# A sixteen-point Hadamard transform of weight tiles: fp32 matmuls in place of GpSimd's additions

**Trace summary.** One profiled execution on the slowest core, in us unless ns is written; L12 is line 12 of the kernel. 1 busy time (PEld: TensorE's weight loads), 2 busy tenths in 40 slices (PEclk: granted clock), 3 DMA queues, 4 the chain that ended last, 5 costly groups with the idle time before them and its releaser, 6 DMA issues. The chain is left out here.

```text
span 424.1 us, 5809 instructions; the slowest of 8 cores (417.5 to 424.1 us)
## 1 busy us (share of the span) xinstructions
PE 335.0 (79%) x2028; PEld 274.4 (65%) x2028; DVE 316.9 (75%) x458; ACT 190.3 (45%) x352; POOL 235.1 (55%) x235
## 2 busy tenths in 40 slices
PE   0686999487696997939787679986859289999995
PEld 0586877265474765727676469754548189999993
DVE  3649979999989999999969692399983737443424
ACT  2554554227143274322663174644324247665641
POOL 4345467846888369993656381575410327556540
PEclk9969899979698899977989696987759689999999
DMA  7982140100602600510370001400019405654101
GB/s 212 310 225 79 61 80 0 49 2 25 173 2 61 197 38 2 149 49 2 99 100 2 0 17 49 164 7 2 2 30 287 154 2 164 212 194 129 56 20 49
DMA packets 35077, 36.65 MB, mean 86 GB/s; under 512 B 4456, under 2 KB 22632, under 8 KB 35048
## 3 DMA queue, kind: packets, MB, share of 16 engines
q1 hardware_dynamic: 32648, 34.42, 26.7%
q0 software_dynamic: 2400, 1.87, 2.9%
HBM read 32.67 MB, written 4.92 MB: 89 GB/s over the span
## 5 line engine op out<-in xcount | busy, mean ns | idle before, releaser
L1054 PE MATMUL pj<-xt_hi,w_hi 128*128 128x256 f32 (+4 forms) x240 | 94.7, 394 | 15.9 <-ACT dt_heads L672 5.4
L1055 PE MATMUL pj<-xt_lo,w_hi 128*128 128x256 f32 (+4 forms) x240 | 86.2, 359 | 0.0
L1056 PE MATMUL pj<-xt_hi,w_lo 128*128 128x256 f32 (+4 forms) x240 | 85.8, 358 | 0.0
L1054 PEld LDWEIGHTS pj<-xt_hi,w_hi 128*128 128x128 f32 (+1 forms) x240 | 50.1, 209 | 25.6 <-issue 13.8
L640 ACT ACTIVATE raw<-pj 128x512 f32<-128x512 f32 (+1 forms) x46 | 23.4, 509 | 87.0 <-PE pj L1056 86.7
L1055 PEld LDWEIGHTS pj<-xt_lo,w_hi 128*128 128x128 f32 (+1 forms) x240 | 50.1, 209 | 8.1 <-issue 3.2
L1056 PEld LDWEIGHTS pj<-xt_hi,w_lo 128*128 128x128 f32 (+1 forms) x240 | 49.5, 206 | 6.2 <-issue 0.2
L844 DVE SCALAR_TENSOR_TENSOR odd_blocks<-raw,scan_vectors,odd_blocks 128x512 f32<-128x512 f32 x54 | 51.9, 1021 | 0.1
L844 DVE SCALAR_TENSOR_TENSOR even_blocks<-raw,scan_vectors,even_blocks 128x256 f32<-128x256 f32 (+1 forms) x84 | 50.5, 662 | 0.2
L1136 PE MATMUL st_ps<-x_weighted,b_rows 128*128 128x512 f32 x56 | 32.1, 703 | 17.4 <-DVE x_weighted L906 16.9
L458 POOL COPY raw<-halo 128x3 f32<-128x3 f32 x45 | 17.7, 394 | 43.1 <-DVE even_blocks L844 26.2
(11 more groups left out here) (224 smaller groups left out, 838.4 us busy)
## 6 DMA issues: line engine op xcount, KB each, us to landing
gu_w_raw<-in_w_gate SPq DMA_DIRECT2D x16, 256.0 KB, 3.1
gu_w_raw<-in_w_up SPq DMA_DIRECT2D x16, 256.0 KB, 3.8
dn_w_raw<-rotated_dram SPq DMA_DIRECT2D x16, 256.0 KB, 2.7
u_tiles<-in_u SPq DMA_DIRECT2D x3, 1024.0 KB, 10.3
odd_blocks<-in_w_in SPq DMA_DIRECT2D x10, 256.0 KB, 11.2
y<-in_w_down SPq DMA_DIRECT2D x2, 1024.0 KB, 10.1
rotated<-in_w_down SPq DMA_DIRECT2D x2, 1024.0 KB, 11.4
rotated_dram<-y SPq DMA_DIRECT2D x2, 1024.0 KB, 5.5
```

The costliest lines, as they stand in the source:

```text
L1054: nc.tensor.matmul(dst, w_hi[:, n, k, 0:m], hi[:, k], start=(k == 0), stop=False)
L1055: nc.tensor.matmul(dst, w_hi[:, n, k, 0:m], lo[:, k], start=False, stop=False)
L1056: ins = nc.tensor.matmul(dst, w_lo[:, n, k, 0:m], hi[:, k], start=False, stop=(k == KD - 1))
```

**Timings so far.**

- median of 3 runs: 426.2 us (425.62 to 427.25)
- the profiled execution: 425.92 us
- its span, slowest core: 424.1 us (417.5 to 424.1 over the cores)
- TensorE matmul / weight load busy: 335.0 us (79%) / 274.4 us (65%)
- VectorE busy: 316.9 us (75%)
- ScalarE busy: 190.3 us (45%)
- GpSimd busy: 235.1 us (55%)
- granted TensorE clock, slowest core: 0.891 of full speed

**Computes.**

```python
x = x + attn(_layernorm(x), ...)      # a Mamba-2 block: in_proj, conv, scan, gate, out_proj
x = x + ffn(_layernorm(x), ...)
# ffn:
x = fwht(x * SU_ug) / SCALE                       # over 512
x = silu(x @ W_gate.T * ...) * (x @ W_up.T * ...)
x = fwht(x * SU_dp) / SCALE                       # over 2048 = 16 tiles of 128
x = x @ W_down.T * (Wscale_dp * SCALE)
```

**Change tried.** The rows of W_down are laid out so that partition p holds rows 16p to 16p+15 (before: partition p holds row p of each of the sixteen tiles). Row 128n + a then lies in partition 8n + a // 16, so sixteen-point transforms across n act across partitions only, among those with the same p mod 8. Each is one fp32 matmul with a 128 x 128 matrix: the Hadamard sign of the two tile indices where p mod 8 agrees, zero elsewhere. VectorE makes that matrix once from the identity and the 128-point Hadamard matrix, in three operations. Sixteen matmuls of 128 x 512 write t_ps; ScalarE copies each back to SBUF. Loads and stores move four rows per partition, contiguous. GpSimd's additions are gone, and had32 is loaded earlier.

```diff
+ROT_CHUNKS = 4
+ROT_ROWS = NI // ROT_CHUNKS
+LOW = P // NI
+ROT_SLOTS = {(1, i): n for n, i in enumerate((1, 3, 5, 7, 9))}
+ROT_SLOTS |= {(2, i): 5 + n for n, i in enumerate((1, 3, 5, 7, 9))}
+ROT_SLOTS |= {(3, i): 10 + n for n, i in enumerate((1, 3, 5, 7, 9))}
+ROT_SLOTS |= {(4, 1): 15}
...
-            wd, ro = (w.rearrange("(n p) c -> p n c", p=P) for w in (a["w_down"], rotd))
+            wd, ro = (w.rearrange("(p b) c -> p b c", b=NI) for w in (a["w_down"], rotd))
...
             load_rot(0)
             load_rot(1)
             load_u(2)
             sp.dma_start(fv[:], a["c_ffn_vecs"]).then_inc(fv_in, 16)
-            sp.dma_start(had32[:], a["c_had"]).then_inc(fv_in, 16)
+            load_rot(2)
             load_u(3)
+            store_rot(0)
             load_u(4)
...
         @block.gpsimd
-            def rotate(n):
...
-                nc.gpsimd.tensor_tensor(d4[:, :, minus, :], s4[:, :, 0, :], s4[:, :, 1, :],
-                                        ALU.subtract if minus else ALU.add).then_inc(rot_step, 1)
...
-                    elif 0 < b < NBK:
-                        for _ in range(2 if i in (4, 5, 8) else 1):
-                            if rotated < all_steps:
-                                rotate(rotated)
-                                rotated += 1
...
         @block.scalar
+            def take_rotated(b, i):
+                if (b, i) in ROT_SLOTS:
+                    n = ROT_SLOTS[b, i]
+                    act.wait_ge(rot_ps, n + 1)
+                    nc.scalar.activation(rot[n // ROT_ROWS][:, n % ROT_ROWS, :], t_ps[:], ACT.Copy).then_inc(rot_done, 1)
...
         @block.vector
+            chain.link(dve, nc.vector.tensor_reduce(same_low[:], ident[:].rearrange("p (n a) -> p a n", a=LOW), AXIS.X, ALU.add))
+            chain.link(dve, nc.vector.tensor_tensor(signed_low[:], same_low[:], had32[:, 0:LOW], ALU.mult))
+            nc.vector.tensor_tensor(tile_had[:].rearrange("p (n a) -> p n a", a=LOW), had32[:].rearrange("p (n a) -> p n a", a=LOW),
+                                    signed_low[:].unsqueeze(1).broadcast_to([P, NI, LOW]), ALU.mult).then_inc(tile_had_ready, 1)
...
         @block.tensor
+                    pe.wait_ge(rot_done, sum(slot < (b - 1, 2 * (k + 1)) for slot in ROT_SLOTS))
...
+            def rotate(b, i):
+
+                n = ROT_SLOTS[b, i]
+                if n == 0:
+                    pe.wait_ge(tile_had_ready, 1)
+                if n % ROT_ROWS == 0:
+                    c = n // ROT_ROWS
+                    pe.wait_ge(rot_in[c % 3], 16 * (c // 3 + 1))
+                if n:
+                    pe.wait_ge(rot_done, n)
+                pe.wait_ge(xt_lo_done, KD * (b + 1) + min(i // 2, KD))
+                nc.tensor.matmul(t_ps[:], tile_had[:], rot[n // ROT_ROWS][:, n % ROT_ROWS, :], start=True, stop=True).then_inc(rot_ps, 1)
```

More of the change, by code:

```diff
@@ L17 @@
 ALU = mybir.AluOpType
+AXIS = mybir.AxisListType
 P = 128
@@ L82 @@
 GU_RAW, DN_RAW = 6, 3
[L83 to L86, removed]
+ROT_CHUNKS = 4
[5 more added lines that the diff above has]
+ROT_SLOTS |= {(4, 1): 15}
+assert len(ROT_SLOTS) == NI
 def r32(ap):
@@ L229, in scan_phase @@
         rot_mem = sb("rotated", [P, TI, OWN])
-        rot = [m[:].rearrange("p t c -> p (t c)").rearrange("p (n c) -> p n c", c=RC) for m in (y, rot_mem, z)]
-        assert NI * RC == TI * OWN
+        rot = [m[:].rearrange("p t c -> p (t c)").rearrange("p (b c) -> p b c", c=DM) for m in (z, rot_mem, y, z)]
+        assert ROT_ROWS * DM == TI * OWN
+        same_low = sb("same_low", [P, LOW])
+        signed_low = sb("signed_low", [P, LOW])
+        tile_had = sb("tile_hadamard", [P, P])
         dr = rot_mem[:].rearrange("p t c -> p (t c)").bitcast(BF16).rearrange("p (k r c) -> p k r c", k=2, r=GRP)
@@ L285, in scan_phase @@
         skip_ready, skip_added = sem("skip_ready"), sem("skip_added")
-        rot_in, rot_step, rot_out = [sem(f"rot_in{i}") for i in range(2)], sem("rot_step"), sem("rot_out")
+        rot_in, rot_out = [sem(f"rot_in{i}") for i in range(3)], sem("rot_out")
+        tile_had_ready, rot_ps, rot_done = sem("tile_had_ready"), sem("rot_ps"), sem("rot_done")
         dve_chain, pool_chain = sem("dve_chain"), sem("pool_chain")
@@ L350, in _ @@
                     sp.dma_start(mask[:], a["c_mask"]).then_inc(consts_in, 16)
+                    sp.dma_start(had32[:], a["c_had"]).then_inc(consts_in, 16)
                     load_u(1)
@@ L353, in _ @@
             sp.dma_start(scanmask[:], a["c_scanmask"]).then_inc(mask_in, 16)
-            wd, ro = (w.rearrange("(n p) c -> p n c", p=P) for w in (a["w_down"], rotd))
+            wd, ro = (w.rearrange("(p b) c -> p b c", b=NI) for w in (a["w_down"], rotd))
             def load_rot(c):
-                sp.dma_start(rot[c % 2], wd[:, :, c * RC:(c + 1) * RC]).then_inc(rot_in[c % 2], 16)
+                sp.dma_start(rot[c], wd[:, c * ROT_ROWS:(c + 1) * ROT_ROWS]).then_inc(rot_in[c % 3], 16)
             def store_rot(c):
-                sp.wait_ge(rot_step, ROT_STEPS * (c + 1))
-                sp.dma_start(ro[:, :, c * RC:(c + 1) * RC], rot[c % 2]).then_inc(rot_out, 16)
+                sp.wait_ge(rot_done, ROT_ROWS * (c + 1))
+                sp.dma_start(ro[:, c * ROT_ROWS:(c + 1) * ROT_ROWS], rot[c]).then_inc(rot_out, 16)
             def load_z(i):
@@ L369, in _ @@
             sp.dma_start(fv[:], a["c_ffn_vecs"]).then_inc(fv_in, 16)
-            sp.dma_start(had32[:], a["c_had"]).then_inc(fv_in, 16)
+            load_rot(2)
             load_u(3)
+            store_rot(0)
             load_u(4)
[L373 to L385, removed]
+            sp.wait_ge(rot_out, 16)
+            load_rot(3)
+            store_rot(1)
+            sp.wait_ge(xnt_ps, KD * NBK)
+            load_z(0)
+            sp.wait_ge(rot_out, 16 * 2)
+            store_rot(2)
+            sp.wait_ge(rot_out, 16 * 3)
+            load_z(1)
+            store_rot(3)
             sp.wait_ge(setup, SETUP)
@@ L417, in _ @@
                         sp.dma_start(o_raw[:, i * HALF:(i + 1) * HALF], ov[:, i * HALF:(i + 1) * HALF]).then_inc(o_in[i], 16)
-            sp.wait_ge(fv_in, 32)
+            sp.wait_ge(fv_in, 16)
             sp.wait_ge(rot_out, 16 * ROT_CHUNKS)
@@ L506, in _ @@
             low_weights(2)
-            rotated, all_steps = 0, ROT_CHUNKS * ROT_STEPS
             for i in range(2):
@@ L536, in _ @@
                         pool.dma_start(dl[:, i], src.unsqueeze(1).broadcast_to([P, GRP, src.shape[1]])).then_inc(setup, 16)
-                    elif 0 < b < NBK:
-                        for _ in range(2 if i in (4, 5, 8) else 1):
-                            if rotated < all_steps:
-                                rotate(rotated)
-                                rotated += 1
                     if b == NBK - 1 and i == 8:
-                        pool.wait_ge(rot_out, 16 * ROT_CHUNKS)
+                        pool.wait_ge(rot_out, 16 * 2)
                         src = a["c_dr"]
@@ L554, in _ @@
                         own_decays()
-            assert rotated == all_steps
             pool.wait_ge(xnt_ps, KD * (NBK + 1))
@@ L692, in _ @@
                         high_part(b + 1, i // 2 - 1)
+                    take_rotated(b, i)
                     if i == 9:
@@ L726, in copy_z @@
             def copy_z(t):
-                act.wait_ge(rot_step, ROT_CHUNKS * ROT_STEPS)
+                act.wait_ge(rot_out, 16 * ROT_CHUNKS)
                 act.wait_ge(z_done, t + 1)
@@ L920, in _ @@
             nc.vector.tensor_scalar(aneg_row, aneg_row, -1.0, None, ALU.mult).then_inc(a_ready, 1)
-            dve.wait_ge(consts_in, 2 * 16)
+            dve.wait_ge(consts_in, 3 * 16)
             dve.wait_ge(zeroed, N_ZERO)
@@ L924, in _ @@
             apply(1)
+            dve.wait_ge(ident_in, 16)
+            chain.link(dve, nc.vector.tensor_reduce(same_low[:], ident[:].rearrange("p (n a) -> p a n", a=LOW), AXIS.X, ALU.add))
+            chain.link(dve, nc.vector.tensor_tensor(signed_low[:], same_low[:], had32[:, 0:LOW], ALU.mult))
+            nc.vector.tensor_tensor(tile_had[:].rearrange("p (n a) -> p n a", a=LOW), had32[:].rearrange("p (n a) -> p n a", a=LOW),
+                                    signed_low[:].unsqueeze(1).broadcast_to([P, NI, LOW]), ALU.mult).then_inc(tile_had_ready, 1)
             for b in range(NBK):
@@ L1147, in _ @@
                         if b == 0:
-                            pe.wait_ge(consts_in, 2 * 16)
+                            pe.wait_ge(consts_in, 3 * 16)
                             pe.wait_ge(zeroed, N_ZERO)
@@ L1165, in _ @@
                         decay_sums(b)
+                    if (b, i) in ROT_SLOTS:
+                        rotate(b, i)
             b, last = NBK, len(TILES[NBK])
@@ L1205, in _ @@
             pe.wait_ge(setup, SETUP)
+            pe.wait_ge(rot_done, NI)
             pe.wait_ge(ee_ready, 1)
```

**After the run.** The kernel now needs 7.3% less time.

The changed kernel takes 394.82 us (median of 9 runs, 393.90 to 396.34), against 426.21 us before (10 runs): a ratio of 0.9274, 95% interval 0.9255 to 0.9293. The profiled execution took 396.05 us, its slowest core 394.3 us.

What follows compares the result with a forecast made beforehand. The prediction took VectorE as the limit of the three 512-token blocks before, TensorE after. Removed waits of 27.2 us less 15.7 us of matmuls gave 11.5, less 3 for ties, stated as 8.7: 417.5 us, range 409 to 426.

Steps and rivals of the forecast that it cites:

- VectorE is held up by GpSimd's additions: Blocks of 512 tokens: VectorE is held up while GpSimd works on SBUF; six convolution steps take 8.69 instead of 4.06 us.
- 27.2 us of TensorE's waits go: Between 60 and 235 us: TensorE's waits for x_weighted (13.2 us), u tiles (7.2) and d_a (6.8) should mostly go.
- Sixteen matmuls cost 15.7 us: Blocks of 512 tokens: sixteen added fp32 matmuls of 128 x 512 cost TensorE 15.7 us.
- The 0.98 us: Cost of one added fp32 matmul: four instructions of that shape, two such matmuls, take 1.96 us.
- 3 us for the ties through the shared PSUM bank: At the rotations: 3 us taken off the gain for the shared-bank ties and for waits that stay.
- up to 444 us if each rotation stalls TensorE by 1 us: Sixteen rotations: stalls and half the old waits staying, 13.6 us removed against 32 added; 435 us likelier; slower: chance 0.12.
- That TensorE would become the limit: Blocks of 512 tokens: with 15.7 us of matmuls added, TensorE replaces VectorE as the limit.
- VectorE's operations for the matrix and the loads in larger pieces, about a microsecond: VectorE's three operations for the block matrix and the loads in larger pieces should together cost about a microsecond.
- the 8.7 forecast: Whole kernel: predicted gain of 8.7 us, giving 417.5 us; chance of faster 0.77.

**Why the prediction was right in its direction and wrong in its size.**

The main cause of the gain: GpSimd's 32 additions over 128 x 1024 elements stretched many of VectorE's operations on SBUF, VectorE set the pace of blocks 1 to 3, and TensorE idled and ran at a lower clock behind it. With the additions alone put back into the changed kernel, it took 430.24 us instead of 396.73. Leaving them out of the kernel before, with nothing in their place, gave 40.6 us (385.10 us beside 425.72); the changed kernel, with the sixteen matmuls, their copies and the larger loads, is 11.6 us above that (396.73).

- *VectorE is held up by GpSimd's additions.* Right. Six convolution steps took 8.69 us beside additions and take 4.06 now; over the three blocks VectorE's busy time fell from 152.0 to 107.0 us and came back to 152.2 with the additions. The Trainium skill, "SBUF — State Buffer", section "Who interferes with whom", says that a VectorE instruction with two SBUF inputs contends with a GpSimd instruction that reads SBUF, that one in a two-port mode contends with GpSimd, and that one with at most one SBUF input outside those modes does not. The trace agrees: a two-input tensor_tensor fell from 2465 to 424 ns, while the one-input reciprocal, which ran beside additions all three times, took 1752 and 1753 ns. The tensor_scalar of u_tiles, one input, fell from 1892 to 539 ns; that fits the two-port case of that page of the Trainium skill, but no run here shows the mode.

- *27.2 us of TensorE's waits go.* This is the step that failed, by size. It added up the three longest lines of waits between 60 and 235 us, and took nothing else of TensorE's time as saved. In the stretch of blocks 1 to 3, 158.45 us long, TensorE was busy 127.58 us and so idle 30.9, and 29.3 of it went when the additions were left out. More important, the other 127.58 us were taken as fixed. The trace of the kernel before shows otherwise, at the longest wait for u_tiles, 5.54 us, one of those that the prediction counted. Its timeline:

```profile
101.78 8.01 DVE L825 TENSOR_SCALAR u_tiles<-u_tiles,mean_var,rstd 128x512 f32<-128x512 f32 x4
...
104.51 5.00 POOL L477 TENSOR_TENSOR z<-rotated 128x1024 f32<-128x1024 f32 x2
...
109.84 1.11 PE L1049 MATMUL t_ps<-ident,u_tiles 128*128 128x128 f32 x4 [5.54 <-DVE u_tiles L825]
...
111.61 0.63 PE L1056 MATMUL pj<-xt_hi,w_lo 128*128 128x512 f32 x1
112.04 0.63 PE L1054 MATMUL pj<-xt_hi,w_hi 128*128 128x512 f32 x1
...
114.40 0.40 PE L1054 MATMUL pj<-xt_hi,w_hi 128*128 128x512 f32 x1
114.64 0.40 PE L1055 MATMUL pj<-xt_lo,w_hi 128*128 128x512 f32 x1
```

  and the windows around it (before the wait, during, after, and later):

```profile
98.00:104.00 6.00, 4.88 (x27) 3.51 (x26) 5.93 (x11) 4.50 (x7) 4.50 (x3) 1.00 0.00 0
104.00:110.00 6.00, 0.46 (x4) 0.22 (x3) 6.00 (x5) 0.48 (x2) 6.00 (x8) 0.78 0.60 175
110.00:113.00 3.00, 3.00 (x10) 2.52 (x11) 2.96 (x4) 0.60 (x1) 3.00 (x4) 0.50 0.78 224
...
119.00:125.00 6.00, 6.00 (x32) 4.66 (x31) 4.23 (x4) 3.07 (x6) 6.00 (x6) 1.00 0.00 0
```

  TensorE idles, the granted clock falls to 0.50 (1.2 instead of 2.4 GHz), and the matmuls after the wait start 0.43 us apart (111.61 to 112.04) instead of 0.24 (114.40 to 114.64) until it rises. The other three long waits end the same way: 6.80 us at 86.48 us, 3.68 at 136.26 and 6.71 at 190.12, and in the 3.96 us that begin at 86.17, 137.67 and 189.16 the clock is 0.50, 0.52 and 0.50. These waits are thus paid for twice, the second time as busy time. The same matmuls were busy 10.6 us less in the kernel without the additions (116.99 against 127.58 us), at a clock of 1.00 instead of 0.90. The Trainium skill, "TensorE: Matmul & The Clock Gate", section "HAM oscillation — how this bites in real kernels", describes this second cost, matmuls that start cold after a gap, in a loop that waits for DMA; the trace agrees with it, 0.43 against 0.24 us. Idle and clock together make 39.9 us in the blocks, and 40.6 us were measured on the whole, where 27.2 stood in the sum.

- *Sixteen matmuls cost 15.7 us.* Too high. With all that came with them they cost 11.6 us, and issuing each one twice cost 12.6 us more. In the blocks alone, fifteen of them lengthen the stretch from 118.54 to 126.88 us, by 8.3, and the second fifteen by 11.0; the other 3.3 us of the 11.6 are not traced to a cause. The 0.98 us was half of a row of four instructions and 1.96 us; such a row counts to the modelled end of its last instruction, and TensorE's next matmul began 1.39 us after the row's start (166.22 to 167.61), which is 0.70 us a matmul. In the changed kernel, where TensorE is the limit, one more measured 0.73 us.

- *3 us for the ties through the shared PSUM bank (a rotation waits for VectorE's split before it, the next transposes for ScalarE's copy), and up to 444 us if each rotation stalls TensorE by 1 us.* Neither came. That TensorE would become the limit was right: it is busy 126.88 of 126.88 us in the changed blocks: VectorE's split and ScalarE's copy are always done in time, since VectorE, with 107 us of work there, keeps up.

- *VectorE's operations for the matrix and the loads in larger pieces, about a microsecond.* No run isolates them, and the sum left this term out. The DMA packet count fell from 35077 to 19716, but the shortest time, 385.10 us, was that of a kernel with the old pieces.

As a sum, 27.2 - 15.7 - 3 gives 8.5 us and not the 8.7 forecast, a slip that changes nothing. The measured terms are 40.6 us where 27.2 stood and 11.6 where 15.7 and 3 stood. All three terms had been set too cautiously, and the clock had been left out. That the measured terms give 29.0 us, the gain of the changed kernel on that chip (29.1 us, 425.82 - 396.73), is no separate check, as both are differences of the same times.

**What to carry to other kernels.**

An engine that is busy all the time may be waiting inside its instructions: compare the shortest and the mean duration of the same shape, and look at what GpSimd does beside the long ones. To see which operations are held up, compare only those that ran beside GpSimd's work. When a long wait of TensorE goes, look at the granted clock behind it too, since busy time measured at a lower clock shrinks as well. What added work on an engine costs depends on where the limit is: with GpSimd's additions back in place the kernel with the matmuls was 4.4 us over the one before (430.24 against 425.82), without the additions 11.6 us over the one without matmuls. Leaving the work out, and doing it twice, gives that price from both sides.

**What was not expected of the hardware.**

VectorE's loss is more than half as long as the additions that cause it: 78.8 us of additions on GpSimd made VectorE busy 152.2 us instead of 107.0, 45 us more. The stretched durations hardly change in another kernel, though the additions there read and wrote other tiles: the means of a group are 1021 ns in both over 54 operations, 2465 and 2467, 1892 and 1894, and of all the held-up groups one alone differs by more than 2% (1099 and 1150 ns).
